# Five rearrangements and an alternating order of rotary and feed-forward weight units in a two-block recurrent kernel

## What was changed

1. **Boundary between the sequences.** The second sequence's first rotary steps move ahead of the first sequence's last additions on VectorE. SyncE loads twelve weight units instead of ten before slot 0, and the first stack read stands behind these loads. Storing the first sequence's result and loading x anew (one store at slot 2, four loads at slot 6) become four stores at slots 24 to 27 and four loads at slots 32 to 35.
2. **Norm turns.** The four transposed chunks of the next normalised input are made in two slots, two each, instead of one.
3. **Ternary stores.** The six stores are issued by SyncE at slot 1 instead of by ScalarE between its copies.
4. **Biases of block 2.** Eight small matmuls for the folded MLP bias become a VectorE product and sum over rows loaded for it; five matmuls for the sums of b2 become GpSimd additions and one matmul.
5. **Rotation tables.** A third table buffer; table 2 is built from the first spreading on, table 3 from layer 1's convolution on, and table steps stand only in items whose look-ahead item is a hidden one, never beside the low parts for down items.
6. **Order of units.** Query units 0, 8, 13, 18 and key units 1, 10, 15, 20 instead of 0, 9, 12, 18 and 1, 10, 13, 19, with feed-forward units between.

```diff
-Q_UNIT, K_UNIT, V_UNIT = (0, 9, 12, 18), (1, 10, 13, 19), 2
-FFN_UNIT = [6, 7, 8, 11, 14, 15, 16, 17] + list(range(20, 34))
+Q_UNIT, K_UNIT, V_UNIT = (0, 8, 13, 18), (1, 10, 15, 20), 2
+FFN_UNIT = [6, 7, 9, 11, 12, 14, 16, 17, 19] + list(range(21, 34))
+def turns_in(s):
+    return {NORM_TURN: (0, 1), NORM_TURN + 1: (2, 3)}.get(s, ())
-RAW_HEAD = 10
+RAW_HEAD = 12
+X_OUT, X_BACK = (24, 25, 26, 27), (32, 33, 34, 35)
...
-                    if u == 8:
+                    if u == 9:
                         write_rows(b, Q_UNIT[0])
                         write_rows(b, K_UNIT[0])
-                        read_rows(b, 0)
+                read_rows(b, 0)
                 for s in range(SCORE_SLOTS + 1):
+                    if b == 0 and s == 1:
+                        for w in range(3):
+                            sp.wait_ge(wp_ready, w + 1)
+                            for x, src in enumerate((tern_pos[w], tern_neg[w])):
+                                sp.dma_start(tern_d[w][x].rearrange("(p n) -> p n", p=P), F32(src[:, :])).then_inc(tern_stored, 16)
...
-                    if b == 1 and s == 2:
-                        sp.wait_ge(combined, 2 * NT)
-                        sp.dma_start(x2_d[0].rearrange("t p e -> p t e"), X[:, :, :]).then_inc(x2_stored, 16)
-                    if b == 1 and s == 6:
-                        sp.wait_ge(x2_stored, 16)
-                        for t in range(NT):
-                            sp.dma_start(X[:, t, :], x_dram[1, t]).then_inc(x_in[t], 16)
+                    if b == 1 and s in X_OUT:
+                        if s == X_OUT[0]:
+                            sp.wait_ge(combined, 2 * NT)
+                        sp.dma_start(x2_d[0, X_OUT.index(s)], X[:, X_OUT.index(s), :]).then_inc(x2_stored, 16)
+                    if b == 1 and s in X_BACK:
+                        if s == X_BACK[0]:
+                            sp.wait_ge(x2_stored, 16 * NT)
+                        sp.dma_start(X[:, X_BACK.index(s), :], x_dram[1, X_BACK.index(s)]).then_inc(x_in[X_BACK.index(s)], 16)
...
-                if l >= 2:
-                    pool.wait_ge(conv_done, l - 1)
-                nc.gpsimd.tensor_scalar(rotation[l % 2][:, :, 0], polar_v[:, 4:6, l], 1.0, 0.0, mult, add).then_inc(tab_step, 1)
+                if l == 2:
+                    pool.wait_ge(centred, 1)
+                if l >= 3:
+                    pool.wait_ge(conv_done, l - 2)
+                nc.gpsimd.tensor_scalar(rotation[l % 3][:, :, 0], polar_v[:, 4:6, l], 1.0, 0.0, mult, add).then_inc(tab_step, 1)
...
-                    if todo and chain not in ("proj", "conv", "mlpout", "var"):
+                    if todo and nxt and nxt[0] == "hid" and chain not in ("proj", "conv", "mlpout", "var"):
                         l, e = todo.pop(0)
                         table_start(l) if e < 0 else table_double(l, e)
...
-                elif step[0] == "conv" and step[1] // 2 + 2 < DEPTH:
-                    l = step[1] // 2 + 2
+                elif step in (("spread", 0), ("conv", 2)):
+                    l = 2 if step[0] == "spread" else 3
                     todo += [(l, -1)] + [(l, e) for e in range(9)]
...
-                    if s == NORM_TURN:
+                    if turns_in(s):
                         pe.wait_ge(proj_free, JOBS * (b + 1))
-                        norm_turn(b + 1)
+                        norm_turn(b + 1, turns_in(s))
...
-                    pe.wait_ge(small1_in, 64)
-                    for l in range(DEPTH):
-                        for fc in range(2):
-                            m = nc.tensor.matmul(small_ps[:, 8 + 2 * l + fc:9 + 2 * l + fc], w1T[0:64, l, fc * P:(fc + 1) * P],
-                                                 vec[0:64, V_LN2 + 4 + l:V_LN2 + 5 + l], start=True, stop=True)
-                    for l in range(DEPTH + 1):
-                        v = V_B2 + l - 1 if l else V_BIN
-                        m = nc.tensor.matmul(small_ps[:, 16 + l:17 + DEPTH], centre_m[:, :], vec[:, v:v + 1].broadcast_to([P, DEPTH + 1 - l]),
-                                             start=l == 0, stop=True, skip_group_check=l > 0)
+                    pe.wait_ge(summed, DEPTH + 1)
+                    m = nc.tensor.matmul(small_ps[:, 16:17 + DEPTH], centre_m[:, :], b2sum[:, :], start=True, stop=True)
...
-                        act.wait_ge(wp_ready, w + 1)
-                        for x, src in enumerate((tern_pos[w], tern_neg[w])):
-                            act.dma_start(tern_d[w][x].rearrange("(p n) -> p n", p=P), F32(src[:, :])).then_inc(tern_stored, 16)
...
+            def first_ropes(b):
+
+                for u in (Q_UNIT[0], K_UNIT[0]):
+                    rope_first(b, u)
+                    rope_second(b, u)
...
-                rope_first(b, Q_UNIT[0])
-                rope_second(b, Q_UNIT[0])
-                rope_first(b, K_UNIT[0])
-                rope_second(b, K_UNIT[0])
-                if b == 0:
+                    first_ropes(0)
...
+                if b < B - 1:
+                    first_ropes(b + 1)
                 for x, i in enumerate(OUT_TILES):
                     dve.wait_ge(combined, 2 * NT * b + x + 1)
                     dve.wait_ge(bias_step, 2 * NT * b + NT + x + 1)
```

More of the change, by code:

```diff
@@ L152, in turn_order @@
             at["max", max_in(s)] = len(at)
-        if s == NORM_TURN:
-            for kc in range(KC):
-                at["xn", kc] = len(at)
+        for kc in turns_in(s):
+            at["xn", kc] = len(at)
         if s == LAST_DOWN:
@@ L278, in program @@
     b2c = sb("b2c", [P, DEPTH + 1], f32)
+    b2sum = sb("b2sum", [P, DEPTH + 1], f32)
     win_mean = sb("win_mean", [P, KC], f32)
@@ L355, in program @@
     w2T = sb("w2T", [P, DEPTH, 2, C1], f32, offset=o_pt + 22528 + 4096)
-    rotation = [sb(f"rotation{n}", [P, 2, S], f32, offset=o_ctx + 4096 * n) for n in range(2)]
+    rotation = [sb(f"rotation{n}", [P, 2, S], f32, offset=(o_ctx, o_ctx + 4096, o_work + 18432)[n]) for n in range(3)]
     xm_hi = sb("xm_hi", [P, KC, S], f32r, offset=o_v)
@@ L373, in program @@
     inv_std = sb("inv_std", [P, 8], f32, offset=o_work + 34816 + 32)
+    w1rows = sb("w1rows", [P, DEPTH, 2, C1], f32, offset=o_work + 8192)
+    w1beta = sb("w1beta", [P, DEPTH, 2, C1], f32, offset=o_work + 10240)
+    beta_rows = sb("beta_rows", [P, DEPTH, C1], f32, offset=o_up + 22528)
     winR = sb("winR", [P, KC, 192], f32, offset=o_work + 12288)
@@ L472, in program @@
     win_in = sem("win_in")
+    beta_in = sem("beta_in")
+    summed = sem("summed")
     win_step = sem("win_step")
@@ L700, in _ @@
             sp.dma_start(winR[:, :, :], A["win"]).then_inc(win_in, 16)
+            sp.dma_start(w1rows[:, :, :, :], A["w1rows"]).then_inc(beta_in, 16)
+            sp.dma_start(beta_rows[:, :, :], A["ln2_b"].partition_broadcast(P)).then_inc(beta_in, 16)
             sp.wait_ge(combined, 2 * NT * B)
@@ L831, in table_start @@
             def table_start(l):
-                if l >= 2:
-                    pool.wait_ge(conv_done, l - 1)
-                nc.gpsimd.tensor_scalar(rotation[l % 2][:, :, 0], polar_v[:, 4:6, l], 1.0, 0.0, mult, add).then_inc(tab_step, 1)
+                if l == 2:
[3 more added lines that the diff above has]
+                nc.gpsimd.tensor_scalar(rotation[l % 3][:, :, 0], polar_v[:, 4:6, l], 1.0, 0.0, mult, add).then_inc(tab_step, 1)
             def table_double(l, e):
-                m, T = 1 << e, rotation[l % 2]
+                m, T = 1 << e, rotation[l % 3]
                 base = l * (1 + 4 * 9) + 1 + 4 * e
@@ L846, in table_double @@
                 nc.gpsimd.tensor_tensor(T[:, 1, m:2 * m], tab_b[:, 0, 0:m], tab_a[:, 1, 0:m], add).then_inc(tab_step, 1)
+            for l in range(DEPTH + 1):
+                if l == 0:
+                    nc.gpsimd.tensor_scalar(b2sum[:, 0:1], vec[:, V_BIN:V_BIN + 1], 1.0, 0.0, mult, add).then_inc(summed, 1)
+                else:
+                    pool.wait_ge(summed, l)
+                    nc.gpsimd.tensor_tensor(b2sum[:, l:l + 1], b2sum[:, l - 1:l], vec[:, V_B2 + l - 1:V_B2 + l], add).then_inc(summed, 1)
             pool.wait_ge(turned, use(B - 1, ("ctxf", KC - 1)) + 1)
@@ L1130, in _ @@
                     if step[1] == 1:
-                        pe.wait_ge(biases_made, 2)
+                        pe.wait_ge(biases_made, 1)
                     norm_turn(3, [step[1]])
                 elif kind == "prep":
-                    pe.wait_ge(small1_in, 64)
-                    for l in range(DEPTH):
-                        for fc in range(2):
-                            m = nc.tensor.matmul(small_ps[:, 8 + 2 * l + fc:9 + 2 * l + fc], w1T[0:64, l, fc * P:(fc + 1) * P],
-                                                 vec[0:64, V_LN2 + 4 + l:V_LN2 + 5 + l], start=True, stop=True)
-                    for l in range(DEPTH + 1):
-                        v = V_B2 + l - 1 if l else V_BIN
```

(33 more changed lines are left out.)

## The computation

```python
xn = layernorm(x)
s = causal_attention(rope(xn @ qkv_w + qkv_b)) @ out_w + out_b      # 32 heads of 16
g = silu((silu(xn @ W_gate.T) * (xn @ W_up.T)) @ W_down.T)
x = x + s * g
xn = layernorm(x)
h = xn @ Win.T + bin
for l in range(4):                                                  # width 64
    h = h + scl[l] * decaying_rotation_scan(silu(layernorm(h) * ln1_w[l] + ln1_b[l]))
    y = layernorm(h) * ln2_w[l] + ln2_b[l]
    h = h + silu(y @ W1[l].T + b1[l]) @ W2[l].T + b2[l]
s = (layernorm(h) * lnl_w + lnl_b) @ Wout.T + bout
g = silu(ternary_octonion_ffn(xn))
x = x + s * g
```

## Where the time went without the edit

| | |
|---|---|
| median of 3 runs | 674.81 us (671.32 to 674.85) |
| profiled execution, its own time | 678.76 us |
| its span | 677.0 us |
| PE / DVE / ACT / POOL busy | 92% / 55% / 41% / 54% |
| mean granted TensorE clock | 0.975 |
| DMA, mean over the span | 123 GB/s |
| the chain of waits, by engine | PE 72%, DVE 9%, DMA 6%, POOL 5%, issue 3% |

### One profiled run, no edit

The page is one execution under the profiler, slowest core; times in us unless marked ns, Lnnn a source line. Parts: engine busy times, 40 slices in busy tenths (PEclk is TensorE's granted clock), DMA queues, the critical chain, the costliest instruction groups (busy, mean ns, idle before and its releaser), DMA issues.

```text
span 677.0 us, 9849 instructions
## 1 busy us (share of the span) xinstructions
PE 621.6 (92%) x3372; PEld 428.2 (63%) x3372; DVE 375.6 (55%) x916; ACT 276.1 (41%) x439; POOL 368.9 (54%) x591
## 2 busy tenths in 40 slices
PE   2978899999999997879999999999999978999996
PEld 2856565666567785546656665677887545757654
DVE  4949668666245592765775653358645240426165
ACT  3514455555634522244555555343122332232323
POOL 4767656555333744865565545347841486730264
PEclk9999999999999999898999999999799987999999
DMA  8687856654312326787575544724500000000002
GB/s 283 185 282 223 254 140 178 179 133 101 119 47 78 88 78 179 208 282 206 127 217 135 132 100 155 274 70 148 187 0 1 1 0 1 0 1 0 1 32 93
DMA packets 59889, 83.24 MB, mean 123 GB/s; under 512 B 17840, under 2 KB 26288, under 8 KB 59840
## 3 DMA queue, kind: packets, MB, share of 16 engines
q1 hardware_dynamic: 56192, 71.35, 36.7%
q10 hardware_dynamic: 3648, 11.27, 4.5%
HBM read 64.78 MB, written 26.99 MB: 136 GB/s over the span
## 4 chain that ended last, share of the span: by engine, by line
PE 72%; DVE 9%; DMA 6%; POOL 5%; issue 3%; ACT 2%; SPq 2%; ACTq 1%; DVEq 0%; POOLq 0%
PE proj_ps L896 8%; PE ctx_ps L1054 6%; PE proj_ps L898 5%; PE proj_ps L897 5%; PE score_ps L926 4%; PE proj_ps L1102 3%; PE proj_ps L1103 3%; PE scoreT_ps L935 3%; DMA rows<-rows_lo 3%; PE score_ps L896 2%; PE score_ps L898 2%; PE score_ps L897 2%; PE scoreT_ps L896 2%; PE scoreT_ps L898 2%; PE scoreT_ps L897 2%
## 5 line engine op out<-in xcount | busy, mean ns | idle before, releaser
L723 POOL TENSOR_TENSOR w_lo<-raw,w_hi 128x512 fp32r<-128x512 f32 x98 | 131.1, 1342 | 71.8 <-ACT w_hi L1253 65.2
L1432 DVE CUSTOM_DVE_ANT_0 score_ps<-score_ps,causal 128x512 f32<-128x512 f32 (+3 forms) x256 | 120.0, 517 | 67.7 <-PE score_ps L926 67.2
L1300 ACT ACTIVATE probs_T<-scoreT_ps 128x1024 f32<-128x1024 f32 (+1 forms) x96 | 84.8, 884 | 83.4 <-PE scoreT_ps L935 82.7
L896 PE MATMUL proj_ps<-xn_hi,w_hi 128*128 128x512 f32 x224 | 101.0, 451 | 5.1 <-DVE gate_silu L1471 2.7
L897 PE MATMUL proj_ps<-xn_hi,w_lo 128*128 128x512 f32 x224 | 89.2, 398 | 0.0
L898 PE MATMUL proj_ps<-xn_lo,w_hi 128*128 128x512 f32 x224 | 89.1, 398 | 0.0
L721 POOL TENSOR_SCALAR w_hi<-raw 128x512 fp32r<-128x512 f32 x50 | 31.1, 621 | 59.2 <-PE proj_ps L898 44.2
L896 PEld LDWEIGHTS proj_ps<-xn_hi,w_hi 128*128 128x128 f32 x224 | 42.5, 190 | 30.4 <-issue 13.5
L926 PE MATMUL score_ps<-k_st,q_st 50*128 50x512 f32 (+3 forms) x256 | 45.1, 389 | 13.8 <-DVE row_max L1432 8.4
L926 PEld LDWEIGHTS score_ps<-k_st,q_st 50*128 50x128 f32 x256 | 21.9, 186 | 54.9 <-issue 28.0
L757 POOL TENSOR_SCALAR_AFFINE_SELECT probs_T<-probs_T 128x256 f32<-128x256 f32 x128 | 50.5, 415 | 10.9 <-ACT probs_T L1300 10.9
(11 more groups left out here) (301 smaller groups left out, 1318.0 us busy)
## 6 DMA issues: line engine op xcount, KB each, us to landing
raw<-w SPq DMA_DIRECT2D x98, 256.0 KB, 2.9
rows<-rows_hi SPq DMA_DIRECT2D x32, 256.0 KB, 3.9
arranged<-tern SPq DMA_DIRECT2D x96, 85.0 KB
q_st<-rows SPq DMA_DIRECT2D x32, 200.0 KB
k_st<-rows SPq DMA_DIRECT2D x32, 200.0 KB
rows<-rows_lo SPq DMA_DIRECT2D x16, 256.0 KB, 4.3
gate_w<-arranged ACTq DMA_DIRECT2D x4, 704.0 KB, 7.1
up_w<-arranged ACTq DMA_DIRECT2D x4, 704.0 KB, 8.0
```

What stands on the lines that cost most here:

```text
L723: nc.gpsimd.tensor_tensor(w_lo[n % SPLIT][:, :], raw[n % RAW][:, :], F32(w_hi[n % SPLIT][:, :]), ALU.subtract).then_inc(unit_ready, 1)
L896: nc.tensor.matmul(acc, lh, rh, start=first, stop=False)
L1300: nc.scalar.activation(probs_T[gp % 4][:, c:c + 2 * w].rearrange("p (h c) -> p h c", h=2), scoreT_ps[:, :, 0:w], ACT.Exp, scale=0.25).then ...
L1432: m = nc.vector.tensor_tensor_reduce(out=block, in0=block, in1=causal[:, S - w:], scale=1.0, scalar=-3e38, op0=ALU.add, op1=ALU.max, accum ...
```

## A guess before measuring

PE was taken to bound the kernel, busy for 92% of the span, so only its idle time or low clock counts. Terms 10 + 8 + 1.5 + 1 = 20.5 us took 674.8 to 654.3; predicted 655 us, range 645 to 667.

## Measured

New time over old: 0.9707, so faster.

The changed kernel took 654.01 us (median of 4 runs, 652.52 to 655.86) against 674.54 us of the kernel before: a ratio of 0.9707, 95% interval [0.9668, 0.9747]. The forecast was 655 us, range 645 to 667. The profiled execution has a span of 652.5 us and a mean granted clock of 0.987 (before 677.0 and 0.975). The profiled execution of the kernel before took 678.8 us itself, above all its timed runs, so the spans differ by 24.5 us and the medians by 20.5.

What follows compares the result with a forecast made beforehand.

Steps and rivals of the forecast that it cites:

- Down items of block 2: 536 to 568 us: PE waits for low parts with table steps between them; tables built beside hidden items give 8 us back.
- The boundary of the sequences: Over 250 to 305 us, idle PE and low clocks cost 15.8 us in all; 10 us expected back.
- more weight units loaded ahead: Boundary: longer lookahead removes a 6.74 us weight load issued behind the stack reads; part of the 10 us.
- x moved to later slots: Boundary: removes the reload of x ahead of the row stores from the chain; part of the 10 us.
- less traffic shortens the third: Boundary: less traffic shortens the chain's third part, a stack read of 5.95 us; part of the 10 us.
- Norm turns: Splitting the norm turns gives about 1.5 of the 3.3 us waited there.
- Stores and small matmuls: Ternary stores off ScalarE's queue and twelve fewer small matmuls: an estimated 1 us together.
- The alternating order: Spreads rotary work on DVE but brings third key rows two slots nearer their use; counted as zero.
- the forecast's reason: In the alternating order, the third key rows come two slots nearer to their use; order counted as zero.
- strongest counter-case: SyncE late at both sequences by some 8 us each, table steps only moving their wait: about 680 us; slower 0.03.

## Afterwards

### Why the sum was right, though its terms were not

**The outcome.** The kernel became 2.9% faster (674.5 to 654.0 us, ratio 0.9707 [0.9668, 0.9747]), almost exactly the forecast 655 us. The main cause is what was forecast: TensorE (PE), which bounds the kernel, waited for less in two places, the boundary between the sequences and the down items of block 2, and with the waits went the low granted clock around them; each place became 10.1 us shorter in the traces. That the sum came within 1 us is luck: the small matmuls of block 2's entry were taken for nearly nothing and gave 4.5 us or more, and the new order of units was taken for nothing and cost 5 to 7.

**Down items of block 2: right, sized 8 us, measured 10.** The forecast was that PE waits for the low parts because GpSimd builds rotation tables between them, and that the low clock goes with the waits. From the first down item to the fifth variance step it took 40.9 us before and 30.8 after. With the tables alone put back to their old places this was 41.2 us and the kernel took 663.7. In the windows of that stretch POOL's busy time is 30.7 us before, 31.0 with the tables put back and 19.7 after. The kernel before, its window and PE's waits in it:

```profile
538.00:578.90 40.90, 34.19 (x142) 22.18 (x143) 9.54 (x12) 13.13 (x27) 30.71 (x58) 0.87 0.00 1
```
```profile
PE proj_ps L1116 <- POOL hsL L871: 3.8, 2, 2.9
PE scoreT_ps L1116 <- POOL hsL L871: 2.8, 2, 1.5
```

PE idles 6.7 us and loses some 4 more to a clock of 0.87 (34.2 us busy against 30.0 after). After the change it idles 1.0 us of 31 at a clock of 1.00. The forecast listed 12.6 us of loss in a window of 32 us and took 8 of them back, with the down items then running at the rate of the low parts. That is the part it had too small: afterwards PE waits 0.4 us for a low part, and its own work sets the rate. The loss itself was priced somewhat high, here and at the boundary, since the missing clock was charged to the whole window and not to PE's busy time alone: over 24.5 busy us a clock of 0.84 costs 3.9 us, not 5.1.

By the Trainium skill (TensorE: Matmul & The Clock Gate, What's actually happening) the clock's level follows how busy TensorE has been lately. The trace agrees in this stretch, with 0.84 to 0.87 where PE idled 6 to 7 of some 41 us and 1.00 where it idled 1 of 31. The sum of idle time alone does not give the level, though: on the way from the first score to slot 12 (the first context matmul) the kernel before idled 4.9 of 33.6 us at a clock of 1.00.

**The boundary of the sequences: right, sized 10 us, measured 10.1.** The stretch from the first sequence's norm turn to the second's first score went from 55.2 to 51.5 us, and from there to slot 12 from 41.6 to 35.2. The forecast gave the gain to three parts: more weight units loaded ahead, x moved to later slots, less traffic for the stack reads. With the head put back alone (ten units loaded ahead instead of twelve, the stack read ahead of the last of them, the rotary steps behind the additions) the two stretches took 53.4 and 39.2 us and the kernel 663.1: PE again waited 1.8 us for a weight unit's low part and 2.6 for the columns of row maxima, both made by GpSimd. With the moves of x put back alone the second stretch took 39.3 us, with a single wait of 6.3 us for the third stack (2.5 in the changed kernel), but the kernel's 655.9 us can't be told from 654.0. That wait needs the new order too: the kernel before has the same early moves of x and waited 2.1 us there, with the new order alone added to it 6.0 us. So the later moves repair, at least in part, what the new order spoils. Stack reads did not become faster: 5.95 us before, 6.67 after, in the chain of waits. That step, "less traffic shortens the third", was wrong for the read; what became faster is the store of the key rows ahead of it, 5.50 us before and 3.78 after.

**Norm turns: right, 1.5 forecast, 2.0 measured** in the second sequence (28.1 to 26.1 us). Each of the two sequences had one wait of 1.6 us for the low part of the normalised input before, and both are gone. The first sequence's norm turn lies inside the 55.2 us of the boundary; with the head put back that stretch was 53.4 us, so some 1.8 us of the boundary's gain may belong here. This part was not undone by itself, so that is argued and not shown.

**Stores and small matmuls: mis-sized, 1 us forecast, 4.5 measured with the matmuls alone put back.** The forecast took twelve fewer matmuls of one to five columns for nearly nothing. In the trace before the thirteen stand as 26 records that take 3.6 us, and behind them the clock is 0.61:

```profile
480.10:483.70 3.60, 3.60 (x28) 3.55 (x27) 3.60 (x4) 0.00 (x0) 3.43 (x4) 0.84 1.02 393
483.70:491.00 7.30, 7.30 (x21) 5.71 (x22) 1.71 (x5) 0.69 (x1) 6.11 (x26) 0.61 0.20 72
```

7.3 us at 0.61 are 2.8 us lost, with PE busy throughout. The stretch to block 2's first norm turn went from 19.1 to 13.0 us; with these matmuls put back alone it took 17.5, and 17.5 also in the kernel before with nothing but the new order, so the last 1.6 us vary with the clock between traces. The rows were in the trace before; they were not looked at. The stores alone are worth nothing that the times can show (654.3 us with them back on ScalarE): ScalarE's tanh came 5.6 us later there and the first score 6.2 us later, and the way from the first score to slot 12 was 4.0 us shorter.

**The alternating order: the step that failed. Forecast zero, it costs 5 to 7 us.** The forecast weighed rotary work spread over slots against key rows that come nearer to their use, and called it even. With the old order and all other parts kept, the kernel took 647.0 us (ratio 0.9533 [0.9495, 0.9572]), 7.0 us less by the medians; the new order alone made the kernel before slower by 0.74% (ratio 1.0074 [1.0036, 1.0111]), 5.0 us. The place that is shown is slots 12 to 18. They take 17.6 to 18.4 us in all seven traces with the new order and 16.1 in both with the old, in both sequences, of which some 0.7 us comes back in the stretch behind them (118.1 against 118.8). All of PE's waits in slots 12 to 18 of the second sequence in the changed kernel are these (with the old order there is none):

```profile
PE score_ps L952 <- DVE row_max L1447: 0.9, 2, 0.6
PE scoreT_ps L961 <- ACT probs_T L1316: 0.2, 1, 0.2
```

In VectorE's order the row maxima waited for stand behind a rotary step. That makes 1.1 us of waiting in a stretch that is 1.6 longer.

The other place is the first twelve slots, where PE waits for the third stack: 3.6 us in one piece in the first sequence of the changed kernel, followed by 5 us at a clock of 0.57. With the old order PE does not wait for this stack there (it waits 1.8 us for the second). In the chain of waits that ends in this piece the store of the key rows took 5.39 us to land (from 61.13) and the stack read behind it 6.13 (from 67.67). The changed kernel's window behind this wait, and the same time with the old order (they do not hold the same work; the figure to compare is the clock, third from the end):

```profile
75.00:80.00 5.00, 5.00 (x22) 2.84 (x22) 1.68 (x5) 2.83 (x4) 3.10 (x4) 0.57 0.49 153
```
```profile
75.00:80.00 5.00, 5.00 (x39) 2.39 (x37) 3.38 (x12) 2.78 (x5) 4.33 (x6) 1.00 0.77 222
```

PE is busy for all 5 us in both, at 0.57 in the one and 1.00 in the other. How much of this is the order's is not shown, as the wait varies: it was 0.9 to 3.6 us in four traces with the same code up to slot 12, which came at 75.5 to 78.3 us in them and at 75.4 with the old order. The key unit of that stack is number 10 in both orders, so the forecast's reason (the third key rows, unit 15 instead of 13) was not where it hurt. Which of the two rotary steps or the queue's order delays this stack was not separated. What the four runs each do show is that the whole kernel keeps the clock better with the old order (0.995 to 0.999 against 0.987 to 0.992); in the profiled pair PE's busy time accounts for 3.5 us of the 6.2 between the spans (611.5 against 608.0).

**The sum.** In spans: 10.1 (boundary) + 10.1 (down items) + 6.1 (small matmuls) + 2.0 (last norm turns) are 28.3 us gained. 4.7 us went back: slot 12 of the first sequence came 1.1 us later (the first score 3.7 earlier, the way from there 4.8 longer), and slots 12 to 18 took 2.0 and 1.6 longer. All other stretches together gain 0.7, which makes the 24.5 us of span within rounding; the medians differ by 20.5, and in which stretch the other 4 us sit is not known. Without the new order the other parts alone took the kernel to 647.0 us, 27.6 below 674.5 by medians from two chips. So the forecast of 20.5 us had its positive terms some 7 us too small and left out the 7 us of the order. Its strongest counter-case was that SyncE's queue comes late at both sequences by 8 us each, by the ternary stores and the longer head. The stretch from the first score to slot 12 did become longer by 4.8 us, at the first sequence alone; with the stores back on ScalarE slot 12 came 2.2 us later still, and with the old head 2.7 us later, so neither of the two alone was its cause.

### What to carry to other kernels

Cut both traces at the starts of the same matmuls and compare stage by stage before any experiment: here a total that matched the forecast to 1 us hid one part of the change that cost 5 to 7, and leaving it out gave 647 us. Price a wait of TensorE with the clock that follows it; in the down items, half of the ten microseconds was the clock. Look up a row for small operations too: thirteen tiny matmuls took 3.6 us, plus the slow stretch behind them. And know how much the same code varies from trace to trace before a stage is charged with a loss: here one stretch varied by 2.4 us.

### What the runs showed of the hardware that was not expected

- The granted clock fell to the lower level (1.2 GHz, 0.61 to 0.73 on average over the window) behind 26 back-to-back matmul records of one to five columns, although PE had no idle time there (3.60 busy of 3.60 us before, 3.00 of 3.00 with the matmuls put back). One such matmul record took about 0.12 to 0.14 us from start to start.
- The same code took 36.0, 36.1, 38.1 and 38.4 us for the way from the first score to slot 12 in four traces, at mean clocks of 0.95, 0.91, 0.88 and 0.88. With the old order, where the clock was 1.00, it took 33.4 us.
- Four transfers ahead of a dependent write in one queue can cost more than their issue time: with x's reloads in front (1.9 us of issue) the write took 6.81 us to land instead of 3.78, and PE's longest wait for the stack grew from 2.5 to 6.3 us. In the kernel before, with the same four reloads in front and the old order, the write took 5.50 us and the wait was 2.1.
- Six stores between ScalarE's copies, of 0.33 to 1.46 us of issue each, delayed its next work by 5.6 us (40.19 against 34.57 us), while on SyncE the same six took from 43.8 to 48.4 us. By the Trainium skill (DMA: Bandwidth & Descriptors, Issuing engines are not separate DMA queues) transfers share the same DMA engines whoever issues them, and another issuer saves only issue time. The runs agree in that the kernel's time did not change by more than the runs vary (654.3 us with the stores on ScalarE, 654.0 with them on SyncE).
